# Order of work on ScalarE and TensorE in the opening and in the head units of a four-layer graph-attention kernel

### What is the reference?

```python
# layer 1, for each head h of 8 (x: 2048x128, adj: 2048x2048, int)
Wh = einsum('nf,hfd->hnd', x, W_heads)
e  = leaky_relu((Wh @ a1)[:, :, None] + (Wh @ a2)[:, None, :], 0.2)
att = softmax(where(adj > 0, e, -9e15), axis=-1)
hp  = elu(att @ Wh)
x1  = concat_heads(hp) @ W_out + b_out          # 1024 -> 128
# whole program: h = relu(layernorm(x)); x = x + layer(h), four times
```

### What does the change do?

The logarithm and exponential of the first layer norm stand ahead of the copies of the attention vectors on ScalarE. Casts and the exponentials of the score rows are ordered anew: the third copy of `Wh` comes before the third cast, the exponentials of half 1 come after the third group of scaled `V` instead of after the cast of block 14, and those of half 0 after the cast of block 14 instead of block 19 (blocks counted from 0). The later layers' vectors move on TensorE from step 14 of unit 0 to step 2 of unit 15, and on ScalarE from between casts to behind the loop over heads. The output projection in units of half 1 is issued after step 11 instead of 10, and the two next projections one step later each.

```diff
-    OUT_AT, DEN_AT = 10, 7
+    OUT_AT, DEN_AT = (10, 11), 7
@@ TensorE
-            def aside(u, q, w):
-                return ((OUT_AT, lambda: (side_free(u, q), out_projection(u, w))),)
+            def aside(u, q, w, c):
+                return ((OUT_AT[c], lambda: (side_free(u, q), out_projection(u, w))),)
@@
             def later_vectors():
-                pe.wait_ge(w_in, 11 * 16)
-                pe.wait_ge(meanw_ready, 1)
+                side_free(2 * H - 2, H - 1)
                 for l in range(3):
                     last = nc.tensor.matmul(side[:, 0, 2 * l:2 * l + 2], WLt[:, l, :], aL_sb[:, l, :], start=True, stop=True)
                 last.then_inc(waL_psum, 1)
+                pe.wait_ge(waL_ready, 1)
@@
-                           (14, later_vectors)))
-            pe.wait_ge(waL_ready, 1)
+                           ))
+            pe.wait_ge(meanw_ready, 1)
+            pe.wait_ge(w_in, 11 * 16)
             with pe.Fori(0, H - 1) as h:
                 w = head_of(W0, h + 1)
-                unit(2 * h + 1, 1, h, aside(2 * h, h, head_of(Wout, h)) + (
-                    (11, lambda: project(h + 1, 0, w, before=4 * h + 2)),
-                    (12, lambda: project(h + 1, 1, w, before=4 * h + 2)),
+                unit(2 * h + 1, 1, h, aside(2 * h, h, head_of(Wout, h), 1) + (
+                    (12, lambda: project(h + 1, 0, w, before=4 * h + 2)),
+                    (13, lambda: project(h + 1, 1, w, before=4 * h + 2)),
                     (14, lambda: project(h + 1, 2, w))))
                 project(h + 1, 3, w)
-                unit(2 * h + 2, 0, h + 1, aside(2 * h + 1, h + 1, head_of(Wout, h)))
-            unit(2 * H - 1, 1, H - 1, aside(2 * H - 2, H - 1, Wout[:, H - 1, :]))
+                unit(2 * h + 2, 0, h + 1, aside(2 * h + 1, h + 1, head_of(Wout, h), 0))
+            unit(2 * H - 1, 1, H - 1, ((2, later_vectors),) + aside(2 * H - 2, H - 1, Wout[:, H - 1, :], 1))
@@ ScalarE
             nc.scalar.preload_act_table_set(LOG_EXP)
+            first_inverse_root()
             act.wait_ge(wa_psum, 1)
...
-            first_inverse_root()
             first_transposed()
             for b in range(NB):
-                cast(b, b + 1)
+                if b < 2:
+                    cast(b, b + 1)
                 first_copy_wh(b)
-            cast(3, 4)
+            cast(2, 4)
@@
             cast(4, 6)
             first_scale_v(1)
-            cast(6, 9)
+            cast(6, 8)
             first_scale_v(2)
-            cast(9, 12)
+            rho_exp(2, 1, H)
+            cast(8, 12)
             first_scale_v(3)
             cast(12, 15)
-            rho_exp(2, 1, H)
-            cast(15, 20)
             rho_exp(4, 0, H)
-            cast(20, 23)
+            cast(15, 22)
             copy_mean(1, H)
             take_mean(mean_w[:, 0:D], 1)
-            cast(23, 24)
-            act.wait_ge(waL_psum, 1)
-            nc.scalar.activation(WL[:, 0:3, D], side[:, 0, 1:6:2], ACT.Copy)
-            nc.scalar.activation(waL[:, 0:3, :], ...).then_inc(waL_ready, 1)
-            cast(24, 2 * NT)
+            cast(22, 2 * NT)
             with act.Fori(0, H - 1) as h:
...
                 take_mean(mean_w[:, bass.ds((h + 1) * D, D)], h + 2)
+            act.wait_ge(waL_psum, 1)
+            nc.scalar.activation(WL[:, 0:3, D], side[:, 0, 1:6:2], ACT.Copy)
+            nc.scalar.activation(waL[:, 0:3, :], ...).then_inc(waL_ready, 1)
             finish(2 * H - 2, 0)
```

More of the change, by code:

```diff
@@ L646, in _ @@
             first_scale_v(1)
-            cast(6, 9)
+            cast(6, 8)
             first_scale_v(2)
-            cast(9, 12)
+            rho_exp(2, 1, H)
+            cast(8, 12)
             first_scale_v(3)
             cast(12, 15)
-            rho_exp(2, 1, H)
-            cast(15, 20)
             rho_exp(4, 0, H)
-            cast(20, 23)
+            cast(15, 22)
             copy_mean(1, H)
             take_mean(mean_w[:, 0:D], 1)
-            cast(23, 24)
-            act.wait_ge(waL_psum, 1)
-            nc.scalar.activation(WL[:, 0:3, D], side[:, 0, 1:6:2], ACT.Copy)
-            nc.scalar.activation(waL[:, 0:3, :], side[:, 0, 0:6].rearrange("p (l s) -> p l s", l=3), ACT.Copy).then_inc(waL_ready, 1)
-            cast(24, 2 * NT)
+            cast(22, 2 * NT)
             with act.Fori(0, H - 1) as h:
@@ L670, in _ @@
                 take_mean(mean_w[:, bass.ds((h + 1) * D, D)], h + 2)
+            act.wait_ge(waL_psum, 1)
+            nc.scalar.activation(WL[:, 0:3, D], side[:, 0, 1:6:2], ACT.Copy)
+            nc.scalar.activation(waL[:, 0:3, :], side[:, 0, 0:6].rearrange("p (l s) -> p l s", l=3), ACT.Copy).then_inc(waL_ready, 1)
             finish(2 * H - 2, 0)
```

### What does the profiler show before the change?

The page is one execution under the profiler, slowest core; times in us unless marked ns, Lnnn a source line. Parts: engine busy times, 40 slices in busy tenths (PEclk is TensorE's granted clock), DMA queues, the critical chain, the costliest instruction groups (busy, mean ns, idle before and its releaser), DMA issues. The chain is left out here.

```text
span 797.0 us, 16514 instructions
## 1 busy us (share of the span) xinstructions
PE 764.2 (96%) x6606; PEld 745.9 (94%) x6606; DVE 636.9 (80%) x1077; ACT 321.9 (40%) x847; POOL 16.1 (2%) x35
## 2 busy tenths in 40 slices
PE   8899799999999999999999999999899989998995
PEld 7689799999999999999999999998799879987995
DVE  4877787887887967978888788785699569966994
ACT  4975462442543444245144244354510362135212
POOL 3010000000000000000000000000000000000000
PEclk9999999999999999999999999999999999999998
DMA  9893000000000000000000000000000000000000
GB/s 293 262 379 127 27 2 27 26 0 26 26 0 26 0 26 26 0 26 1 25 26 0 26 26 0 0 1 1 1 2 1 1 1 2 1 1 0 0 26 26
DMA packets 13852, 29.31 MB, mean 37 GB/s; under 512 B 1280, under 2 KB 7552, under 8 KB 13824
## 3 DMA queue, kind: packets, MB, share of 16 engines
q1 hardware_dynamic: 11136, 20.00, 7.5%
q0 software_dynamic: 2688, 8.92, 3.1%
HBM read 27.80 MB, written 1.11 MB: 36 GB/s over the span
## 5 line engine op out<-in xcount | busy, mean ns | idle before, releaser
L365 PE MATMUL acc<-V,probs 128*128 128x129 f32 x5632 | 638.5, 275 | 6.8 <-DVE probs L863 4.9
L365 PEld LDWEIGHTS acc<-V,probs 128*128 128x128 f32 x5632 | 633.3, 192 | 12.4 <-DVE probs L863 6.6
L863 DVE SCALAR_TENSOR_TENSOR probs<-rho,t_now,adjT 128x1024 f32<-128x1024 f32 x336 | 410.4, 1278 | 31.8 <-PE acc L365 21.8
L613 ACT ACTIVATE hpT<-rows 32x256 f32<-32x256 f32 x240 | 99.4, 414 | 76.1 <-DVE rows L900 73.5
L598 ACT ACTIVATE fill<-mean_now,empty 128x128 f32<-128x128 f32 x160 | 48.9, 393 | 102.5 <-DVE den L876 102.4
L908 DVE TENSOR_TENSOR X<-X,side 128x512 f32<-128x512 f32 x32 | 22.0, 689 | 61.2 <-PE side L389 61.2
L605 ACT ACTIVATE rows<-rows 128x512 f32<-128x512 f32 x44 | 27.7, 630 | 73.2 <-DVE rows L885 48.2
L885 DVE SCALAR_TENSOR_TENSOR rows<-acc,den,fill 128x128 f32<-128x128 f32 x160 | 43.9, 344 | 4.4 <-ACT fill L598 3.7
L549 ACT ACTIVATE V<-v_now 128x4 f32<-128x4 f32 x28 | 5.8, 209 | 83.7 <-PE side L300 83.7
L389 PE MATMUL side<-Wout,hpT 128*128 (+1 forms) x256 | 32.8, 283 | 5.2 <-ACT hpT L613 4.9
L389 PEld LDWEIGHTS side<-Wout,hpT 128*128 128x128 f32 x256 | 31.3, 200 | 5.6 <-issue 5.1
(11 more groups left out here) (142 smaller groups left out, 299.8 us busy)
## 6 DMA issues: line engine op xcount, KB each, us to landing
stage<-in_adj_t_dram SPq DMA_DIRECT2D x32, 512.0 KB, 6.0
rho<-rho_dram POOLq DMA_DIRECT2D x15, 512.0 KB, 3.9
X<-in_x_dram SPq DMA_DIRECT2D x2, 512.0 KB, 4.5
out_dram<-X SPq DMA_DIRECT2D x2, 512.0 KB, 3.2
W0t<-in_W_t_dram SPq DMA_DIRECT2D x1, 512.0 KB, 5.2
W<-in_L_gnn_W_heads_dram SPq DMA_DIRECT2D x1, 512.0 KB, 6.5
Wout<-in_L_gnn_W_out_dram POOLq DMA_DIRECT2D x1, 512.0 KB, 8.6
WL<-in_L_gnn_W_dram POOLq DMA_DIRECT2D x2, 64.0 KB, 5.5
```

Of the source, the lines that this page charges most:

```text
L365: last = nc.tensor.matmul(group(c, k), probs[:, j % RING, k * P:(k + 1) * P], V[:, j, :], start=(j == 0 and k % PER_BANK == 0), stop=(j == ...
L613: last = nc.scalar.activation(hpT[b:b + Q, :, a:a + Q], rows[a:a + Q, 1, :, b:b + Q], ACT.Copy)
L863: nc.vector.scalar_tensor_tensor(probs[:, j % RING, :], rho[:, c * CH:(c + 1) * CH], t_now[:, j:j + 1], adjT[:, j, c * CH:(c + 1) * CH], A ...
```

### How fast was the old version?

| | before |
|---|---|
| median of 3 runs | 800.75 us (799.79 to 801.05) |
| profiled execution: time | 798.67 us |
| profiled execution: span of the trace | 797.0 us |
| mean granted TensorE clock | 0.993 of full speed |
| TensorE matmul busy | 764.2 us, 96% of the span |
| VectorE busy | 636.9 us, 80% |
| ScalarE busy | 321.9 us, 40% |

### What did the forecast say?

TensorE was taken to set the pace in the head units, only its waits and slowed clock costing time: 1.8 + 4.9 + 1.6 - 0.8 = 7.5 us gained, giving 793.3 us, range 790.8 to 797.2.

### What happened to the run time?

New time over old: 0.9936, so faster.

The changed kernel took 795.59 us (median of 4 runs, 794.59 to 796.11) against 800.78 us (median of 4): 5.2 us less, a ratio of 0.9936 with a 95% interval of 0.9919 to 0.9953. The profiled execution took 794.59 us with a span of 792.9 us, 4.1 us shorter than the span before. The traces thus account for 4.1 us, and the interval allows 3.8 to 6.5 us. The profiled execution of the kernel before was among its shorter ones: 34 others, taken beside the experiments, lasted 798.32 to 802.82 us at mean granted clocks of 0.993 to 0.983, the seven above 801.5 us at 0.985 or less.

What follows compares the result with a forecast made beforehand.

Steps and rivals of the forecast that it cites:

- 1.8 us in the opening: Opening: normalised rows come about 1.4 us sooner with the logarithm first; copying the third block before its cast adds some 0.4.
- 4.9 us for the whole wait of TensorE before its first output projection: First output projection: earlier casts and one tile of 1.8 us more before it remove TensorE's whole 4.91 us wait on ScalarE.
- 1.6 us for the clock behind that wait: After the projection's wait: granted clock averaged 0.83 over 10 us; about 1.6 us lost beyond the idle should go too.
- 0.8 us in the last head unit: Given back: about 0.5 us of TensorE waiting for ScalarE's vector copy, about 0.3 us of exceeded slack at the first normalisation.
- ScalarE's stop for the later layers' vectors: ScalarE, mid-cast: idled 4.20 us for these vectors, so casts and the fill behind them ended only at 70.5 us.
- the casts follow the transfers and should end near 65 us: ScalarE's casts: without the vectors' block and with the opening sooner, they end near 65 instead of 70.5 us.
- its sentence on the other side: Sooner exponentials hold up casts and transfers, second unit's wait stays, later projections starve VectorE's lead: about 802.5 us; slower had 0.03.
- The 0.3 us for the norm at the end: Last head unit: normalisation ended at 547.6 us, transposes began at 549.18; a projection one tile later exceeds that slack by 0.3.

### Why the forecast had the direction and the places right and the main term too large

The forecast was 793.3 us, a gain of 7.5 us, made of 1.8 us in the opening, 4.9 us for the whole wait of TensorE before its first output projection, 1.6 us for the clock behind that wait, less 0.8 us in the last head unit. Measured were 795.59 against 800.78 us, 5.2 us, and 4.1 us between the two traces.

The main cause of the gain is that one wait and the clock behind it. TensorE stood 4.91 us before the projection in the second unit and then ran its 16 matmuls in 3.46 us at a granted clock of 0.66; with the change it stood 3.00 us, and they took 2.05 us at 1.00. Together 3.3 us. How long it waits is set by ScalarE's casts of the adjacency: in the traces of all eight kernels the projection began 16.2 us after ScalarE started to fill empty rows, which it does directly behind the last cast. The projection one step later is the strongest part: with it alone (and the two that follow it) put back to where they were the kernel took 800.03 us, a ratio of 0.9995 (0.9980 to 1.0010) to the kernel before. Of that loss, 1.37 us were a wait in the last head unit, which the move of the later layers' vectors causes and the later step hides. The logarithm ahead of the attention vectors also works through that wait: with it put back, the casts ended 2.4 us later, the wait was 3.81 us, the clock fell behind it, and the time was 798.82 us. ScalarE's stop for the later layers' vectors, which the forecast had named as what holds the casts up, is a smaller part: with these vectors alone back in their old place the casts ended 1.5 us later, the wait was 3.81 us and the time 797.26 us, which is not clear of the changed kernel's.

The step that failed is "the casts follow the transfers and should end near 65 us ... so the whole 4.9 us should go". They ended at 68.5 us, and 3.0 us of wait stayed. The forecast took the order of the exponentials for neutral. In fact ScalarE made four scaled blocks of `V` and two exponentials, with 0.56 us of waiting for VectorE, before it cast block 8; that cast began at 32.62 instead of about 29.5 us, its staging buffer came free that much later, and the transfers fell to 198 GB/s from 35 to 40 us. With only the order of the exponentials and of the casts from block 6 on taken back, they moved 383 GB/s there, the casts ended at 65.9 us, the wait was 0.60 us, and the time was 792.11 us, a ratio of 0.9895 (0.9871 to 0.9918). So the forecast's 65 us was the mark of a change without this part. With block 8 alone cast ahead of the exponentials the kernel took 793.03 us, with a wait of 1.55 us. Holding back only the store and the load that the early exponentials allow gained nothing (796.94 us): the buffer held too long is the cause, not the earlier load. The forecast had named the held-up casts in its sentence on the other side, but priced them as a kernel of 802.5 us, slower than before, which they did not make it.

The opening: 1.8 us were forecast for the start of unit 0 and 2.70 us were measured. The logarithm gave 1.40 us of them, as putting it back shows, and the third copy of `Wh` ahead of its cast about 0.4 us, read from the traces and not tested alone; both are about as forecast. Another 0.57 us came from the clock, which was low (0.70 from 15 to 20 us) in the trace of the kernel before while the first product of all heads ran (4.44 us) and was not in the changed one (3.87 us); the remaining 0.3 us no run took apart. But the first 32 matmuls of unit 0 ran at a lower clock, 5.45 instead of 4.02 us, so 1.27 us were left. No term stood for either.

The clock behind the wait: 1.6 us were forecast and 1.41 us measured on the projection's matmuls. The term came out near its size although its reason did not: the forecast had the clock recover because the whole wait would go, and 3.00 us of wait stayed. That is luck. It was also not a gain of the whole kernel in these traces, since the 1.43 us lost to the clock at the start of unit 0 cancel it. In the traces the clock stayed at 1.00 behind the waits of 3.00 and 3.06 us, and it fell behind those of 3.81 us (two kernels) and 4.91 us (two), where 1.4 to 2.4 us went with it. The Trainium skill, "TensorE: Matmul & The Clock Gate", section "What's actually happening", says that half rate is the state to which the engine's clock returns when it idles and that activity releases it. The waits of 3.81 and 4.91 us agree with it, while the clock stayed at 1.00 behind 3.00 us of idle.

The last head unit: 0.8 us were forecast to be given back. The later layers' vectors cost about 1.1 us there (0.73 us of matmuls and 0.33 us of waiting), but 0.75 us of these had left unit 0, which the forecast counted in neither place. The 0.3 us for the norm at the end did not come: the transposes followed the unit without a wait. The forecast had read the slack there, 1.6 us, from the rows that ScalarE normalises (ready at 547.6 us in the kernel before); the transposes begin with the four that VectorE normalises, which ended at 546.95 us, 2.2 us ahead of them:

```profile
545.84 1.11 DVE L788 TENSOR_SCALAR xn<-X,mv,nwt 128x128 f32<-128x128 f32 x4
```

What the forecast missed is that these vectors now also stop ScalarE: the fill in the last head unit began 4.1 us after its reciprocal (519.79 and 515.71 us), and only the projection's later step hides that; with the projection at step 10 it waited 1.37 us there.

What stays open is why the clock falls at the start of unit 0 in the changed kernel (0.66 from 25 to 30 us) and did not in the one trace of the kernel before (1.00), where it had been low from 15 to 20 us (0.70). It fell at the start of unit 0, to 0.55 to 0.71, in all six kernels with one part of the change altered too, the one with the logarithm in its old place among them; no run took the other changes of the opening apart. With one trace of each kernel, it is not shown either that the fall belongs to the change and not to the execution. The parts do not add up either: they meet in the same wait, and a little more wait also costs clock.

### What carries over to other kernels?

Where an engine both frees the buffers of a stream and does other work in order, price each piece of work put ahead of a freeing by the transfer time that it takes away, even if nothing waits at that place: here one cast begun 3 us late came back some 50 us later as 1.45 us of wait on another engine, and together with the casts held up behind it as 2.4 us. A wait of the pacing engine is worth more than its length when its clock falls behind it; one step of 1.8 us put ahead of the waiting work gained 4.4 us here, in wait, in clock and in the last head unit together, the last only because another part of the change had moved a stop there. When work is moved out of a tight stretch, look for what stands behind it in its new place.

### What did the runs show of the hardware that was not expected?

The granted TensorE clock fell at the start of unit 0 (0.66, 32 matmuls in 5.45 instead of 4.02 us) although the idle just before it was 1.94 us in both traces, the same as in the kernel before, where it stayed at 1.00. Nor does the work just ahead of it tell the two apart: in the 5 us before unit 0's first matmul TensorE was busy 2.57 us in the changed kernel and 2.16 us, so less, in the kernel before. Why it fell in the one and not in the other was not settled.

The clock also differs between executions of one and the same kernel. Ten executions of the changed kernel with the logarithm put back lie in three groups: 796.2 to 796.5 us at a mean granted clock of 0.992 to 0.994, 798.6 to 799.5 us at 0.989 to 0.990, and 801.0 to 801.7 us at 0.986. A trace shows the clock of one such execution.
